# The output bias of an attention layer is added to x on GpSimd and no longer by a product on TensorE

### Which function is being tuned?

```python
# layer 0: masked attention of 8 heads over the graph, then the output projection, x added, layer norm
q = (x @ Wq + bq); k = (x @ Wk + bk); v = (x @ Wv + bv)          # per head, 32 wide
scores = where(adj == 0, -inf, q @ k.T / sqrt(32))
h = softmax(scores) @ v
h = h @ Wo + bo
y = h + x
x1 = (y - mean(y)) * rsqrt(var(y) + 1e-5) * gamma0 + beta0
# layer 1: for each of 4 labels the mean of the neighbours' x1, then a dense layer, a gated unit, layer norm
out = relu(agg(adj, x1) @ Wd.T + bd)
r = sigmoid(out @ Wri.T + bri + x1 @ Wrh.T + brh); z = sigmoid(out @ Wzi.T + bzi + x1 @ Wzh.T + bzh)
n = tanh(out @ Wni.T + bni + r * (x1 @ Wnh.T + bnh))
result = layernorm((1 - z) * n + z * x1) * gamma1 + beta1
```

### What does the change do?

The bias row is loaded into all 128 partitions, and in the set-up VectorE adds `bv @ Wo` to it in one operation, where it made three bfloat16 parts before. After each graph's x has come in, GpSimd adds the row to all 8 row tiles of x in one operation. The four products of ones with the bias parts go from TensorE's queue, and the first product with Wo of each row tile starts the accumulation. The two transposed blocks of shifts use the same buffer, and the second copy waits for the store of the first. Three small moves of the bias parts and the waits on them go as well.

```diff
--- before.py
+++ after.py
@@ -58,7 +58,7 @@
 COLUMNS = ("bv", "bq", "bk", "bd", "bri", "brh", "bzi", "bzh", "bni", "bnh")
 ALL_01 = N // 4
 N_SETUP = 5
-N_LATE = 7
+N_LATE = 8
 PAIRS = QUARTERS * NT * 2
 PART = 16 * 3 * GH
 
@@ -102,7 +102,7 @@
                out_sb=4, prob_made=64, prob_masked=64, prod_made=4, pv_done=32, r_ps=4, rec_in=256, recip_in0=16,
                recip_in1=16, recip_made=1, rest_made=2, rstd_made=2, rt_made=4, s_made=4, st_ps=64, stats_made=8,
                sums_out=16, sums_ps=1, sums_sb=1, t_made=4, wd_ps=4, x1T_ps=4, x1T_sb=4, x1_in=16, x1_saved=16,
-               x1c_made=2, xT_in=16, y_ps=4, y_sum=4, z_ps=4, zt_made=4)
+               x1c_made=2, xT_in=16, x_biased=1, y_ps=4, y_sum=4, z_ps=4, zt_made=4)
 FINISHED = dict(eps2_added=1, fin_made=1, fin_normed=4, fin_ps=2, fin_saved=16, fin_scaled=1, mv2_made=4,
                 rstd2_made=1, st2_made=4)
 TURNED_LAST = dict(scaled_mean2=1, shift2_made=1)
@@ -140,7 +140,7 @@
         beta0 = sb("beta0", [P, DC], F32)
         bd_beta = sb("bd_beta", [P, DC], F32)
         row = {k: sb(f"row_{k}", [P, D], F32) for k in ("g1", "b1")}
-        bo_rows = sb("bo_rows", [3, D], BF16)
+        bo_full = sb("bo_full", [P, D], F32)
         ident = sb("ident", [P, P], F32)
         ones = sb("ones", [P, P], BF16)
         half_power = sb("half_power", [P, NT], F32)
@@ -162,7 +162,7 @@
         shift_r = sb("shift_r", [P, H, NT], F32R)
         excess = shift_r[:, :, :].bitcast(F32)
         rowsum = sb("rowsum", [P, H, NT], F32)
-        shift = [sb(f"shift{g}", [GH * NT, P], F32) for g in range(G)]
+        shift = [sb("shift", [GH * NT, P], F32)] * G
         recb = recip[:, HALF:N]
         sums_rows = bias[3][0:H * NT, 0:2 * P].bitcast(F32)
         counts_rows = bias[2][0:NT, 0:2 * P].bitcast(F32)
@@ -225,10 +225,6 @@
 
         adj_t = [adj_t0[:, :], whole(x1c, I32)] + [turned[:, e, :, :].bitcast(I32).rearrange("p c n -> p (c n)") for e in range(NH)]
 
-
-        bo_sum, bo_rest = recip[0:1, 0:D], recip[0:1, D:2 * D]
-        bo_parts = recip[0:1, HALF:HALF + 3 * D // 2].bitcast(BF16).rearrange("p (i d) -> p i d", i=3)
-
         label_adj = [buf[:, :, :].bitcast(I32).rearrange("p a b -> p (a b)").rearrange("p (k n) -> p k n", k=NT // 2)
                      for buf in (xT, vals)]
         label_mask = edge[:, :, :].bitcast(F32)
@@ -241,7 +237,7 @@
         GP = [ctx.enter_context(nc.psum_tensor(f"GP{i}", [P, N], F32)) for i in range(2)]
         GB = [GP[i // 2][:, i % 2 * HALF:(i % 2 + 1) * HALF] for i in range(4)]
 
-        names = """k_in q_in cols_in x_first x_second ident_zero ident_made query_scaled bias_sums full_made setup_in late_in wv_in bias_ps setup_made bo_in xT_in x1_in adjn_in0 adjn_in1 adjt_in0 adjt_in1 adjt_in2 adjt_in3
+        names = """k_in q_in cols_in x_first x_second ident_zero ident_made query_scaled bias_sums full_made setup_in late_in wv_in bias_ps setup_made xT_in x1_in x_biased adjn_in0 adjn_in1 adjt_in0 adjt_in1 adjt_in2 adjt_in3
             proj_ps hi_made lo_made stack_moved00 stack_moved01 stack_moved10 stack_moved11 vals_ps vals_sb bias_made edge_made more_read
             score_ps score_sb exp_made shift_ps shift_sb shift_moved0 shift_moved1 recsum_made shift_rounded excess_made excess_exp sum_shifted
             st_ps prob_made prob_masked pv_done att_sb sums_ps sums_sb sums_out rec_in
@@ -331,13 +327,13 @@
                     for k, column in (("g0", gamma0), ("b0", beta0)):
                         sp.dma_start(column[:, :], a[k].rearrange("(c p) -> p c", p=P),
                                      allow_slow_non_contiguous=True).then_inc(s["setup_in"], 16)
-                    sp.dma_start(bo_sum, a["bo"].rearrange("(o d) -> o d", o=1)).then_inc(s["setup_in"], 16)
+                    sp.dma_start(bo_full[:, :], a["bo"].partition_broadcast(P)).then_inc(s["setup_in"], 16)
 
                 def load_late():
                     for k, w in w1.items():
                         sp.dma_start(w[:, :, :], a["W" + k].rearrange("(c p) n -> p c n", p=P)).then_inc(s["late_in"], 16)
                     sp.dma_start(row["g1"][:, :], a["g1"].partition_broadcast(P)).then_inc(s["late_in"], 16)
-                    sp.dma_start(row["b1"][:, :], a["b1"].partition_broadcast(P)).then_inc(s["bo_in"], 16)
+                    sp.dma_start(row["b1"][:, :], a["b1"].partition_broadcast(P)).then_inc(s["late_in"], 16)
 
                 def first_loads():
 
@@ -370,9 +366,6 @@
                     load_late()
                     for i in range(6, NT):
                         load_adjT(0, i)
-                    sp.wait_ge(s["setup_made"], 6)
-                    for i in range(3):
-                        sp.dma_start(bo_rows[i:i + 1, :], bo_parts[:, i, :]).then_inc(s["bo_in"], 16)
 
                 def phase_a(b, more_to_come):
                     if before:
@@ -391,8 +384,6 @@
                     sp.wait_ge(s["sums_out"], up("sums_out", 16))
                     if before:
                         sp.wait_ge(s["agg_sb"], up("agg_sb", 0))
-                    else:
-                        sp.wait_ge(s["bo_in"], 64)
                     spread_sums(0)
                     save_turned("counts", counts_dram, counts_rows)
                     sp.wait_ge(s["counts_out"], up("counts_out", 16))
@@ -585,8 +576,6 @@
                         return
                     bank = 3 - i % 2
                     if i == 0:
-                        if not before:
-                            pe.wait_ge(s["bo_in"], 64)
                         pe.wait_ge(s["att_sb"], up("att_sb", 3))
                         if prepare:
                             pe.wait_ge(s["lo_made"], up("lo_made", 8))
@@ -596,12 +585,10 @@
                         pe.wait_ge(s["att_sb"], up("att_sb", 4))
                     if i >= 2:
                         pe.wait_ge(s["y_sum"], up("y_sum", i - 1))
-                    pe.matmul(GB[bank][:, :].rearrange("p (t d) -> p t d", t=2), ones[0:3, :], bc(bo_rows[:, :], [3, 2, D]),
-                              start=True, stop=False)
                     for t in range(2):
                         for c in range(DC):
                             last = pe.matmul(GB[bank][:, t * D:(t + 1) * D], hT[i // 2][:, c, (2 * (i % 2) + t) * P:(2 * (i % 2) + t + 1) * P],
-                                             w0["o"][:, c, :], start=False, stop=(t == 1 and c == DC - 1))
+                                             w0["o"][:, c, :], start=(c == 0), stop=(c == DC - 1))
                     last.then_inc(s["y_ps"], 1)
 
                 def finish(f, banks):
@@ -649,7 +636,7 @@
                             if before:
                                 pe.wait_ge(s["s_made"], up("s_made", 0))
                             else:
-                                pe.wait_ge(s["setup_made"], 9)
+                                pe.wait_ge(s["setup_made"], 4)
                         if tw == 0 and k >= 2:
                             pe.wait_ge(s["att_sb"], up("att_sb", k - 1))
                         if tw == 0 and k == 1 and before:
@@ -1316,7 +1303,7 @@
                         return
                     pair = slice(2 * i, 2 * i + 2)
                     if i == 0:
-                        dve.wait_ge(s["x1_in"], up("x1_in", 16))
+                        dve.wait_ge(s["x_biased"], up("x_biased", 1))
                     dve.wait_ge(s["y_ps"], up("y_ps", i + 1))
                     dve.tensor_tensor(x1[:, pair, :], GB[3 - i % 2][:, :].rearrange("p (t d) -> p t d", t=2), x1[:, pair, :],
                                       ALU.add).then_inc(s["y_sum"], 1)
@@ -1419,8 +1406,8 @@
 
                         if prepare:
                             dve.wait_ge(s["shift_ps"], up("shift_ps", g + 1))
-                            if update:
-                                dve.wait_ge(s["shift_out"], up("shift_out", 0))
+                            if update or g > 0:
+                                dve.wait_ge(s["shift_out"], up("shift_out", 16 * g))
                             dve.tensor_copy(shift[g][:, :], shift_bank(g)[0:GH * NT, 0:P]).then_inc(s["shift_sb"], 1)
 
                     def agg_in(mh, dh):
@@ -1485,17 +1472,7 @@
                     def set_up():
 
                         dve.wait_ge(s["bias_ps"], 2)
-                        dve.tensor_tensor(bo_sum, bo_sum, GB[0][0:1, 0:D], ALU.add).then_inc(s["setup_made"], 1)
-                        dve.wait_ge(s["setup_made"], 1)
-                        dve.tensor_copy(bo_parts[:, 0, :], bo_sum).then_inc(s["setup_made"], 1)
-                        dve.wait_ge(s["setup_made"], 2)
-                        dve.tensor_tensor(bo_rest, bo_sum, bo_parts[:, 0, :], ALU.subtract).then_inc(s["setup_made"], 1)
-                        dve.wait_ge(s["setup_made"], 3)
-                        dve.tensor_copy(bo_parts[:, 1, :], bo_rest).then_inc(s["setup_made"], 1)
-                        dve.wait_ge(s["setup_made"], 4)
```

(12 more changed lines are left out.)

### What did one profiled run look like?

How to read it: one execution, slowest core, us unless ns; L and a number is a source line. 1 busy time by engine, 2 the same in 40 slices (tenths; PEclk the granted TensorE clock), 3 DMA queues, 4 the chain that set the end, 5 groups by cost and what they waited for, 6 DMA issues and landing times. The chain is left out here.

```text
span 1897.5 us, 21925 instructions
## 1 busy us (share of the span) xinstructions
PE 1768.8 (93%) x7374; PEld 834.4 (44%) x7397; DVE 1625.5 (86%) x2498; ACT 1359.9 (72%) x2005; POOL 154.3 (8%) x144
## 2 busy tenths in 40 slices
PE   7879999999999999899998999999999999989895
PEld 2533454435444354433554345443544335443342
DVE  4898988898899998999888989889889998899823
ACT  3896678875888758876688757887588776887411
POOL 1000020001001020010200101000200102001100
PEclk9759999899998999999998999989999899989998
DMA  6613432244312443033422243124421244210000
GB/s 172 203 55 89 93 121 93 75 96 110 111 46 84 102 128 101 23 108 92 129 96 81 73 101 133 61 74 112 125 92 34 96 95 134 100 35 29 17 23 23
DMA packets 70917, 169.05 MB, mean 89 GB/s; under 512 B 14145, under 2 KB 26498, under 8 KB 70786
## 3 DMA queue, kind: packets, MB, share of 16 engines
q1 hardware_dynamic: 66322, 150.83, 27.4%
q0 software_dynamic: 4480, 16.78, 2.6%
HBM read 99.89 MB, written 17.33 MB: 62 GB/s over the span
## 5 line engine op out<-in xcount | busy, mean ns | idle before, releaser
L1096 ACT ACTIVATE scores<-scores,negmax 128x1024 f32<-128x1024 f32 x480 | 549.1, 1145 | 158.8 <-DVE negmax L1406 156.8
L1073 ACT ACTIVATE ground<-SP 128x1024 f32<-128x1024 f32 x512 | 497.5, 1026 | 197.9 <-PE SP L636 193.2
L1361 DVE TENSOR_TENSOR ground<-ground,edge 128x1024 f32<-128x1024 f32 x512 | 595.6, 1219 | 51.0 <-ACT ground L1073 51.0
L1406 DVE CUSTOM_DVE_ANT_0 scores<-SP,bias 128x1024 f32<-128x1024 f32 x472 | 566.7, 1221 | 57.3 <-PE SP L490 32.8
L636 PE MATMUL SP<-qst,kst 97*128 97x512 f32 x1024 | 381.2, 479 | 5.8 <-DVE shift L1424 1.7
L490 PE MATMUL SP<-kst,qst 96*128 96x512 f32 x896 | 357.7, 495 | 19.8 <-DVE negmax L1406 19.3
L636 PEld LDWEIGHTS SP<-qst,kst 97*128 97x128 f32 x1024 | 176.8, 202 | 253.4 <-ACT ground L1073 203.8
L659 PE MATMUL GP<-ground,vals 128*32 128x512 f32 x2048 | 280.3, 620 | 2.9 <-DVE ground L1361 2.7
L490 PEld LDWEIGHTS SP<-kst,qst 96*128 96x128 f32 x896 | 157.6, 190 | 160.3 <-issue 72.6
L1096 ACT ACTIVATION_READ_ACCUMULATOR scores<-scores,negmax 128x1 f32 x480 | 90.2, 188 | 0.0
L659 PEld LDWEIGHTS GP<-ground,vals 128*32 128x32 f32 x2048 | 40.7, 109 | 100.9 <-DVE ground L1361 52.9
(11 more groups left out here) (152 smaller groups left out, 1976.7 us busy)
## 6 DMA issues: line engine op xcount, KB each, us to landing
adj_n<-in_adj SPq DMA_DIRECT2D x64, 512.0 KB, 4.1
turned<-in_adjT SPq DMA_DIRECT2D x32, 512.0 KB, 4.4
kst<-adj_t SPq DMA_DIRECT2D x120, 128.0 KB, 2.4
qst<-scores SPq DMA_DIRECT2D x84, 128.0 KB, 2.4
qst<-final SPq DMA_DIRECT2D x128, 64.0 KB, 2.0
adj_t<-in_adjT SPq DMA_DIRECT2D x16, 512.0 KB, 3.9
x1c<-in_adjT SPq DMA_DIRECT2D x16, 512.0 KB, 3.5
x<-in_x SPq DMA_DIRECT2D x8, 1024.0 KB, 5.8
```

The lines of the kernel that those rows point to most:

```text
L1073: act.activation(probs[q % PSLOTS][:, 2 * hp:2 * hp + 2, :], SP[p % 2][:, :].rearrange("p (h n) -> p h n", h=2), ACT.Exp).then_inc(s["prob ...
L1096: act.activation(tile, tile, ACT.Exp, scale=-1.0, bias=negmax[:, h, t:t + 1], accum_out=rowsum[:, h, t:t + 1]).then_inc(s["exp_made"], 1)
L1361: dve.tensor_tensor(tile, tile, bc(edge[:, t, j % NH * HALF:(j % NH + 1) * HALF], [P, 2, HALF]), ALU.min).then_inc(s["prob_masked"], 1)
L1406: dve.tensor_tensor_reduce(out=tile, in0=bank[:, :], in1=bias[t % BIAS_SLOTS][:, :], scale=-1.0, scalar=-NEG_INF, op0=ALU.add, op1=ALU.min ...
```

### How long did it take before?

| what | value |
|---|---|
| time, median of 3 | 1899.05 us (1898.01 to 1902.95) |
| the profiled execution's own time | 1899.06 us |
| its span | 1897.5 us |
| TensorE busy | 1768.8 us, 93% |
| VectorE busy | 1625.5 us, 86% |
| ScalarE busy | 1359.9 us, 72% |
| GpSimd busy | 154.3 us, 8% |
| bias products L599 | 32, 371 to 385 ns each, first at 224.4, last at 1789.7 us |
| masks on VectorE L1361 | 512, mean 1219 ns |
| GpSimd subtraction L1697, 128x1024 f32 | 16, mean 1892 ns |
| GpSimd's store of the output of the first graph's second half L1681 | starts at 390.74 us, 0.85 us |

### What was predicted before the run?

It took TensorE to set the pace at each graph's last two products, with all three engines near their limits next. Savings of 5.1 + 1.8 = 6.9 us, 6.4 counted, gave 1892.7 us, range 1887.5 to 1898.5 us.

### Faster or slower?

Slower: a run takes 1.7% more time than it did.

The changed kernel takes 1931.83 us (median, 1930.05 to 1932.74) against 1899.05 us before: ratio 1.0167, 95% interval [1.0156, 1.0178]. It is 32.8 us slower. The span of its profiled execution is 1929.8 us against 1897.5 us, 32.3 us longer.

A forecast was written before the change was run, and what follows sets the result against it.

The forecast's parts named there:

- 58 us of slack: GpSimd's added 3.8 us addition in the second graph: GpSimd is free at 391.6 us, the sum needed at 450.
- the masks' 1.15 us beside GpSimd's small operations: VectorE's masks beside GpSimd's work were said to keep 1.15 us each, while GpSimd's own operation takes 1.87 us.
- the strongest way to a slower kernel: GpSimd's addition holds VectorE's masks for its whole length in all eight graphs: 30 us, giving 1922 us; slower had chance 0.07.
- The bias products: End of each graph, TensorE's queue: two of four products lie on the path, 0.32 us each, 5.1 us saved.
- The first two products: Products with Wo at each graph's end: VectorE shows no idle time, so TensorE's time is hidden behind the masks.
- The six small operations on the bias: Set-up on VectorE, 97.92 to 100.09 us: one addition of 0.40 us replaces them, 1.8 us less.
- The shared place of the shifts: Shared buffer of the shifts: it waits for a store issued many tiles before, so it costs nothing.

### Why was the prediction wrong?

The forecast was 1892.7 us, in a range of 1887.5 to 1898.5 us; the changed kernel took 1931.83 us.

**The main cause of the outcome.** While GpSimd added the bias row to x, reading SBUF, VectorE could not run a mask, whose two inputs both lie in SBUF. (SBUF is the on-chip memory of all operands here but TensorE's results, which lie in PSUM.) One mask in each of the eight graphs was held: it took 6.2 us in place of 1.22 us in six of them, 5.6 us in the first and 5.0 us in the last. With the addition left out the kernel took 1885.83 us in place of 1931.83 us; with such an addition put alone into the kernel before, it took 1941.8 us in place of 1901.26 us; with a GpSimd fill at the same place, which reads nothing, it took 1888.4 us, and four masks beside the fill took their usual 4.62 us.

The Trainium skill, page "SBUF — State Buffer", section "Who interferes with whom", says that a VectorE instruction with two inputs in SBUF contends with a GpSimd instruction that reads SBUF and not with one that only writes it. By that rule the addition holds the masks and the fill doesn't; the 6.23 us mask beside the addition and the unchanged masks beside the fill agree.

**Point 1: GpSimd's addition was taken as free. This is the step that failed.** The forecast priced it at 3.8 us on an engine with 58 us of slack and took from the masks' 1.15 us beside GpSimd's small operations that VectorE isn't held up. For the addition in one piece the slack was there. (Cut into eight pieces it wasn't in every graph: in the last they took 51.65 us, and VectorE's first addition of x waited 3.36 us for them.) But an engine's slack says nothing about what its instruction does to the others while it runs. Two misreadings lie behind this step:

- The GpSimd operations used as evidence cover 4 columns. One of them took 1.87 us beside masks, and 1.04 us elsewhere. That may have been a sign that the two engines wait for each other, with GpSimd doing the waiting there; no run tests it. From 4 columns nothing follows for 2,048.
- The trace of the kernel before held the opposite case with a long operation. In the last graph GpSimd's subtraction over 1,024 columns overlaps VectorE's normalisation of x, an operation with one tensor input, in SBUF: four of its tiles took 2.95 us, where four take 1.35 us with no such operation beside them.

The kernel before, last graph:

```profile
1793.64 1.35 DVE L1338 TENSOR_SCALAR x<-x,mv,rstd 128x256 f32<-128x256 f32 x4
...
1795.22 1.89 POOL L1697 TENSOR_TENSOR ground<-x 128x1024 f32<-128x1024 f32 x1
1795.27 2.95 DVE L1338 TENSOR_SCALAR x<-x,mv,rstd 128x256 f32<-128x256 f32 x4 [0.28 <-POOL rstd L1691]
```

It comes once in the kernel. The other long GpSimd operations run beside score tiles, which read one of their two operands from PSUM, and beside the conversion of an adjacency tile to bfloat16, whose one input lies in SBUF. All of those keep their length. The changed kernel, second graph:

```profile
476.80 4.23 POOL L1687 TENSOR_TENSOR x1c<-ground 128x1024 bf16<-128x1024 f32 x2
...
477.45 1.22 DVE L1393 CUSTOM_DVE_ANT_0 scores<-SP,bias 128x1024 f32<-128x1024 f32 x1
...
478.59 0.69 DVE L1335 TENSOR_SCALAR bias<-adj_n 128x1024 bf16<-128x1024 int32 x1
```

So nearly all the GpSimd work of this kernel stood beside VectorE operations that aren't held by it, and the change put 4.5 us per graph beside those that are.

**Point 2: the size of the loss.** As the strongest way to a slower kernel the forecast named a hold of the masks for the whole length of GpSimd's addition, with 3.8 us per graph and 1922 us, and gave slower a chance of 0.07. By mechanism that was right, by size too low. From the spans, the changed kernel against itself without the addition: 1929.8 - 1884.8 = 45.0 us. VectorE's busy time takes 1661.2 - 1622.8 = 38.4 us of this, 4.8 us per graph (5.0 us in six graphs, 4.4 us in the first, 3.7 us in the last): the addition takes 4.55 us and not twice a 1,024-column subtraction, 3.8 us, and a mask beside it was held for up to 0.5 us more.
**Point 3: the bias products were worth about twice what was counted.** The forecast took 0.32 us each, for two of the four in each graph, 5.1 us in all. With them gone, and no addition, the way from the first to the last addition of x fell from 14.33 to 12.64 us in each of seven graphs and from 10.79 to 9.94 us in the last: 7 x 1.69 + 0.85 = 12.7 us. The span fell by 12.7 us too (1897.5 to 1884.8 us), but that the two agree is in part chance: ahead of the first of these additions of x 2.3 us were saved (it starts at 227.03 us before, at 224.71 us after), from there to the first one of the last graph 9.4 us, where the ways give 11.8 us, and behind it 0.9 us. Two reasons for the larger saving:

- Each product cost 0.5 us and not 0.32 us. From the third to the fourth addition of x, with one product between, the way fell from 2.70 to 2.21 us. From start to start of the product and the next one is 0.32 us, but the weights of that next one were loaded only when it began, at 459.60 us in the kernel before; without the bias product the load at 455.31 us runs 0.23 us ahead of its product at 455.54 us. The forecast counted the product and not the weight load that it kept from overlapping.
- The first two products were not hidden. VectorE showed no idle time at its first two additions, but TensorE fell behind there, and VectorE paid for it at the next score tile, with 0.36 us of waiting that is gone without the products. From the second to the third addition the way fell by 1.17 us (6.02 to 4.85 us): two products at 0.31 us and one at 0.5 us make 1.1 us.

**Point 4: the set-up.** The six small operations on the bias were forecast to save 1.8 us. From the start of the set-up to the next score tile took 4.07 us before (97.92 to 101.99) and 2.25 us after (100.06 to 102.31), so 1.8 us were saved there. They can't be seen at the first mask: VectorE came to the set-up 2.1 us later, and the first mask started at 135.9 us before and at 136.2 us after. In the profiles of all eight kernels that start lies between 135.5 and 137.5 us, with the small load of the bias row (135.9 and 137.4 us) as with the large one (135.5 to 137.5 us), so it shows neither the saving nor a delay by the load. Whether the 2.3 us saved ahead of the first addition of x hold the 1.8 us stays open.

**Together.** Of the 32.3 us in the spans, the saving is -12.7 us and the addition +45.0 us. The shared place of the shifts costs nothing that shows: the kernel without the addition, at 1885.83 us, has it too.

### What carries over to other kernels?

Before work goes to GpSimd, look at what VectorE executes at the same time. Here operations with two inputs in SBUF were held while GpSimd read there (6.2 us against 1.22 us for one mask), and so was one normalisation with a single float32 tensor as input. Score tiles with an operand in PSUM and the conversion of the adjacency (0.69 us) were not, so that all inputs lie in SBUF doesn't settle it. Judge it by a GpSimd operation of like size beside the same VectorE operation, not by one of 4 columns, and look at the longest of a group, not at its mean. Of the three ways to do the addition, one GpSimd operation took 1931.83 us, eight pieces 1906.41 us and VectorE 1903.78 us. None of them was faster than the bias products on TensorE (1899.05 to 1901.26 us): the eight pieces stand at 1.0031 [1.002, 1.0043] of the kernel before and VectorE at 1.0016 [1.0002, 1.003].

### What did the runs show of the hardware?

- GpSimd's addition of a broadcast row over 128x2048 f32 took 4.55 us in seven of the eight graphs, and VectorE's 2.29 us. The Trainium skill, page "GPSIMD Engine Reference", section "3.1 Elementwise — side-by-side cycle accounting", has 4497 and 2293 ns for a tensor_tensor addition over 2,048 float32 columns; the trace agrees.
- The one-input GpSimd operation over the same columns took 5.4 us, longer than the two-input one. The same page of the Trainium skill, section "4.1 Engine selection", has GpSimd at about line rate with one input. Here it was slower than with two; as it ran beside masks, its record may hold waits of its own, which this run doesn't separate.
- Which engine waits can't be read from which record starts first: the held mask starts at 391.39 us and the addition that held it at 391.97 us. In the last graph GpSimd waited first, while four masks ran back to back; its addition took 7.77 us, and a mask was held from where VectorE had executed an operation with a PSUM operand (L1298). The changed kernel, last graph:

```profile
1761.32 4.62 DVE L1348 TENSOR_TENSOR ground<-ground,edge 128x1024 f32<-128x1024 f32 x4
1762.56 7.77 POOL L1666 TENSOR_TENSOR x<-x,bo_full 128x2048 f32<-128x2048 f32 x1
...
1765.86 0.68 DVE L1298 TENSOR_TENSOR turned<-GP,recip 128x512 f32<-128x512 f32 x1
1766.46 9.51 DVE L1348 TENSOR_TENSOR ground<-ground,edge 128x1024 f32<-128x1024 f32 x5
```

- Operations that take turns cost GpSimd much: eight pieces took 12.45 us in all between masks, against 4.55 us in one, and 51.65 us in the last graph, where none of them held a mask.
- TensorE's granted clock fell from 1.00 (2.4 GHz) to 0.50 (1.2 GHz) while TensorE stood 4.17 us for the held mask, and stayed there for 3.4 us; without the addition it was 1.00 at that place.
